# A Perceiver block on one core: scores, exponentials and values handed over by one bank of four heads, and the maxima placed otherwise

### What is the reference?

```python
q = (query @ Wq + bq).reshape(B, Nq, H, D).transpose(0, 2, 1, 3)        # 128 queries, 16 heads of 16
k = (key_value @ Wk + bk).reshape(B, Nkv, H, D).transpose(0, 2, 1, 3)   # 12544 keys
v = (key_value @ Wv + bv).reshape(B, Nkv, H, D).transpose(0, 2, 1, 3)
attn = jnp.einsum('bhqd,bhkd->bhqk', q, k) * scale
attn = jax.nn.softmax(attn, axis=-1)
x = jnp.einsum('bhqk,bhkd->bqhd', attn, v).reshape(B, Nq, Cq)
return x @ Wo + bo
```

### What does the change do?

Scores, exponentials and value products signal and wait by half a unit (one bank of `st`, four heads) instead of by a unit (two banks, eight heads). Each exponential of 128x1024 becomes two of 128x512, so `s_full` and `exp_done` count twice as fast. The b steps per double unit become 5, 4, 5, 5, 4, 5, 4 instead of 4, 4, 4, 4, 3, 7, 6 (the first chunk: 8, 8, 8, 8, 4, 5, 4 instead of 8, 8, 8, 8, 0, 7, 6), and those of the chunk after next may begin in double unit 4 instead of 5: the maxima of the next chunk are done after four of the seven double units. The place of the row step, ahead of double unit 5, stays.

```diff
-        per_pair = ((8, 8, 8, 8, 0) if c == 0 else (4, 4, 4, 4, 3)) + (7, 6)
+        per_pair = ((8, 8, 8, 8, 4) if c == 0 else (5, 4, 5, 5, 4)) + (5, 4)
...
-            limit = c + 1 if w < 5 else c + 2
+            limit = c + 1 if w < 4 else c + 2
...
-                    sp.wait_ge(sem(f"{lay}_s_full"), (c - KBUFS + 1) * UNITS)
+                    sp.wait_ge(sem(f"{lay}_s_full"), 2 * (c - KBUFS + 1) * UNITS)
...
-                        pe.wait_ge(sem(f"{lay}_exp_done"), c * UNITS + n + 1)
                         t, hf = n // 2, n % 2
                         for hh in range(8):
                             h = 8 * hf + hh
+                            if hh % 4 == 0:
+                                pe.wait_ge(sem(f"{lay}_exp_done"), 2 * (c * UNITS + n) + hh // 4 + 1)
                             last = mm(st[:, 2 * (n % 2) + hh // 4, (hh % 4) * TOK:(hh % 4 + 1) * TOK],
                                       kst[0:STACKED + 1, c % KBUFS, h, t * P:(t + 1) * P], qst[:, c % 2, h])
-                        last.then_inc(*signal(f"{lay}_s_full"))
+                            if hh % 4 == 3:
+                                last.then_inc(*signal(f"{lay}_s_full"))
...
-                        pe.wait_ge(sem(f"{lay}_exp_done"), c * UNITS + n + 3)
                         for hh in range(8):
                             h = 8 * hf + hh
                             g, j = h // 4, h % 4
+                            if j == 0:
+                                pe.wait_ge(sem(f"{lay}_exp_done"), 2 * (c * UNITS + n) + hh // 4 + 5)
...
-                        act.wait_ge(sem(f"{lay}_s_full"), c * UNITS + n + 1)
                         act.wait_ge(sem(f"{lay}_pv_done"), c * UNITS + n + 1)
-                        nc.scalar.activation(pbuf[:, n % 2],
-                                             st[:, 2 * (n % 2):2 * (n % 2) + 2].rearrange("p b k -> p (b k)"),
-                                             ACT.Exp).then_inc(*signal(f"{lay}_exp_done"))
+                        for half in range(2):
+                            act.wait_ge(sem(f"{lay}_s_full"), 2 * (c * UNITS + n) + half + 1)
+                            nc.scalar.activation(pbuf[:, n % 2, half * 512:(half + 1) * 512], st[:, 2 * (n % 2) + half],
+                                                 ACT.Exp).then_inc(*signal(f"{lay}_exp_done"))
...
-                V.memset(alpha[:, 1], 0.0).then_inc(sem(f"{lay}_exp_done"), 2)
+                V.memset(alpha[:, 1], 0.0).then_inc(sem(f"{lay}_exp_done"), 4)
```

### What does the profiler show before the change?

The page is one execution under the profiler, slowest core; times in us unless marked ns, Lnnn a source line. Parts: engine busy times, 40 slices in busy tenths (PEclk is TensorE's granted clock), DMA queues, the critical chain, the costliest instruction groups (busy, mean ns, idle before and its releaser), DMA issues.

```text
span 1333.9 us, 30134 instructions
## 1 busy us (share of the span) xinstructions
PE 1145.3 (86%) x13043; PEld 765.2 (57%) x13043; DVE 718.0 (54%) x1356; ACT 694.2 (52%) x995; POOL 202.3 (15%) x114
## 2 busy tenths in 40 slices
PE   8889999999999997617899989999999999998777
PEld 4356556655555565516796355656555555565565
DVE  2555565555556564388223555565555565564252
ACT  3356665666656656442213356566666565655322
POOL 0222212222212110000000222122221211210000
PEclk9799999999999999868999799999999999989899
DMA  9453444344334350340806644443443444340270
GB/s 217 117 129 95 111 113 112 96 100 101 99 87 112 84 164 2 120 165 0 315 2 141 150 111 112 112 111 97 100 100 90 97 112 109 73 139 2 79 261 5
DMA packets 83925, 144.90 MB, mean 109 GB/s; under 512 B 9992, under 2 KB 73360, under 8 KB 83280
## 3 DMA queue, kind: packets, MB, share of 16 engines
q1 hardware_dynamic: 82896, 142.85, 40.4%
q10 hardware_dynamic: 896, 0.12, 0.1%
HBM read 64.64 MB, written 0.15 MB: 49 GB/s over the span
## 4 chain that ended last, share of the span: by engine, by line
PE 69%; DVE 19%; ACT 6%; issue 4%; DMA 1%; SPq 0%; ACTq 0%; DVEq 0%
PE ring L542 36%; PE st L542 16%; PE ot L542 15%; DVE mpart L1257 10%; ACT work L991 2%; ACT arena L957 2%; PE ring L689 1%; DVE arena L1396 1%; PE ring L657 1%; DMA arena<-rows 1%; DMA wkv<-L_wkv 0%; SPq L386 0%; DVE mneg L1262 0%; DVE nmb L1265 0%; ACT arena L1027 0%
## 5 line engine op out<-in xcount | busy, mean ns | idle before, releaser
L1257 DVE TENSOR_REDUCE mpart<-ring 128x1 f32<-128x448 f32 x896 | 526.1, 620 | 410.9 <-PE ring L542 406.7
L991 ACT ACTIVATE work<-st 128x1024 f32<-128x1024 f32 x392 | 381.4, 1021 | 171.5 <-PE st L542 167.0
L542 PE MATMUL ring<-arena,qst 96*128 96x448 bf16 x896 | 310.4, 377 | 27.4 <-ACT arena L957 14.3
L542 PE MATMUL st<-qst,arena 97*128 97x128 bf16 x3136 | 245.4, 226 | 0.0
L542 PE MATMUL ot<-work,arena 128*17 128x128 f32 x6272 | 222.7, 279 | 21.0 <-ACT work L991 20.3
L542 PEld LDWEIGHTS st<-qst,arena 97*128 97x128 bf16 x3136 | 212.3, 101 | 44.1 <-issue 17.5
L503 POOL TENSOR_TENSOR arena<-arena 128x896 f32<-128x896 f32 x52 | 98.1, 1886 | 669.0 <-ACT arena L964 668.7
L542 PEld LDWEIGHTS ot<-work,arena 128*17 128x17 f32 x6272 | 152.5, 98 | 77.0 <-ACT work L991 38.2
L542 PEld LDWEIGHTS ring<-arena,qst 96*128 96x128 bf16 x896 | 83.0, 99 | 166.4 <-issue 74.5
L542 PE MATMUL ring<-wkv,warena 64*128 64x256 f32 (+1 forms) x784 | 154.7, 394 | 3.9 <-ACT arena L975 3.2
L542 PE MATMUL ring<-warena,wkv 128*128 128x448 f32 x448 | 153.9, 582 | 2.3 <-DMA warena<-ctxT 1.1
(11 more groups left out here) (281 smaller groups left out, 670.7 us busy)
## 6 DMA issues: line engine op xcount, KB each, us to landing
arena<-arena SPq DMA_DIRECT2D x336, 224.0 KB, 3.6
arena<-ffn_W SPq DMA_DIRECT2D x16, 1024.0 KB, 13.1
warena<-ctxT SPq DMA_DIRECT2D x28, 448.0 KB, 3.9
warena<-ctxT SPq DMA_DIRECT2D x56, 224.0 KB, 4.6
arena<-f SPq DMA_DIRECT2D x2, 4096.0 KB, 25.2
arena<-scratch_bc SPq DMA_DIRECT2D x1, 2048.0 KB, 7.1
arena<-rows SPq DMA_DIRECT2D x1, 1792.0 KB, 7.0
warena<-w_in_proj SPq DMA_DIRECT2D x1, 1024.0 KB
```

What stands on the lines that cost most here:

```text
L542: return nc.tensor.matmul(o, l, r, start=start, stop=stop, **kw)
L991: nc.scalar.activation(pbuf[:, n % 2], st[:, 2 * (n % 2):2 * (n % 2) + 2].rearrange("p b k -> p (b k)"), ACT.Exp).then_inc(*signal(f"{lay} ...
L1257: V.reduce_max(mpart[:, 2 * h + hf:2 * h + hf + 1], ring[:, BANKS[step][0], 0:HALF], AX_X).then_inc(*signal(f"{lay}_b_max"))
```

### How long did it take before?

| | before |
|---|---|
| median of 3 executions | 1334.6 us (1331.09 to 1335.19) |
| the profiled execution | 1336.05 us, span 1333.9 us |
| TensorE busy (matmul / weight load) | 86% / 57% |
| VectorE busy | 54% |
| ScalarE busy | 52% |
| chain that ended last | PE 69%, DVE 19%, ACT 6%, issue 4% |

### What was expected?

TensorE was taken to bound both attention layers, losing mostly one wait per chunk. The sum was 1334.6 - 55 - 26 - 8 + 32 + 8 = about 1285 us, range 1262 to 1309.

### What happened to the run time?

Change in run time: -3.6%.

The kernel after the change takes 1284.6 us (median of 4, 1283.7 to 1286.4); beside it the kernel before took 1332.8 us (median of 4, 1330.5 to 1335.2). The ratio is 0.964, with a 95% interval of 0.9615 to 0.9664: faster by 3.6%, 48 us. The profiled span fell from 1333.9 to 1281.9 us.

The account below looks back on a forecast made before the run.

Parts of the forecast that it names:

- 55 us of waits for the maxima: At the transpose ending a maximum (L657): queued a double unit later than its maxima, it loses about 55 us of waits.
- 26 us of slow clock: TensorE behind the transpose's wait: eight score matmuls slowed twice per chunk, about 1 us more each chunk, 26 us removed.
- the clock fall during the wait: At the transpose of the maxima: the clock falls while TensorE waits, with 0.65 granted behind the wait.
- shorter bursts would give 8 us: End of double units 5 and 6: shorter bursts of maxima give back about 8 us more.
- 32 us would be given back behind the projections: Double units 0, 2 and 3: second maximum waits for ScalarE's copy; three waits in some 24 chunks cost about 32 us.
- splitting the exponentials would cost 8 us and save little: ScalarE, 52% busy: most extra cost hidden, 8 us counted for double units 4 to 6; earlier half starts save little.
- each extra exponential would cost ScalarE 0.16 us, 62 us in all: ScalarE's split exponentials: estimated 590 ns per half against 1021 ns whole, 0.16 us per unit, 62 us over 392 units.
- The forecast slower end: All 62 us land on the chain through late ring-bank releases, clock stays low: about 1365 us; chance of slower 0.05.

### Why the prediction's total was right, and which of its steps were not

The main cause of the measured outcome is that TensorE no longer stands in front of the transpose of the new maxima. Before, it waited there 56.9 us in 26 places, and in eleven of the eighteen steady chunks that began with such a wait the clock fell behind it. After, the wait is 3.9 us in all and a steady chunk runs at a granted clock of 1.00. Moving that transpose back to right behind the last maxima, with nothing else touched, brought 46.0 us of that wait back and took the kernel from 1284.6 to 1365.4 us. Against this stand 24.6 us of new waits behind projections. The finer hand-over carries a smaller part: the new order of the maxima alone took 1305.6 us. Point by point:

- That 55 us of waits for the maxima would go: 53.0 us went (56.9 to 3.9). The double unit of work that now lies in front of the transpose, 2.7 us of TensorE's time, is long enough to hide the last reductions.
- That 26 us of slow clock would go, 1 us behind each of 26 waits: 17.8 us went in the twenty steady chunks of the two layers, in eleven of them at 1.6 us each (35.17 us at full clock, about 36.8 us at 0.95). So a fall was rarer than assumed and cost more. More went in the layers' ends, where 0.84 was granted in one interval before and 1.00 after; it is not separated. Nor did the clock fall during the wait, as the prediction has it: 1.00 was still granted from 307.50 to 309.70 us, while TensorE waited, and 0.50 from 311.20 to 314.00 us, behind it.
- That shorter bursts would give 8 us: the waits for single reductions fell by 7.6 us, from 11.3 to 3.7 us; what they were worth in time is not tested alone.
- That 32 us would be given back behind the projections, where a second maximum needs a ring bank still being copied out: the waits for those copies grew by 24.6 us, from 19.9 to 44.5 us. With one of the two maxima put ahead of each projection, 37.9 us of them went and the kernel took 1259.3 us, 25.3 us less. The mechanism held; the term was too large by 7 us of waits, and by more in time, as a wait here was worth about two thirds of its length.
- That splitting the exponentials would cost 8 us and save little, "since steady chunks hardly wait for exponentials": this step failed. It was read from a trace of the old order. In the new order double units 4 and 6 hold four maxima each and no projection, the wait for the transpose is gone, and whole-unit exponentials arrive late behind both: with the new order alone TensorE waits 35.2 us for them in 118 places and the kernel takes 1305.6 us. That the wait used to give ScalarE its time is argued from the places of the new waits. The halves bring that to 1284.6 us, 20.9 us less where 8 us more were forecast (uncertain by some 3 us: beside the one run the kernel before took 1336.0 us, beside the other 1332.8 us). With the old order kept, the halves alone brought 5.9 us.
- The order alone was in turn summed too high: without the 8 us for the split, the 55, 26 and 8 us removed and the 32 us given back make 1334.6 - 89 + 32 = 1278 us, and it measured 1305.6 us. The two errors, 28 us one way and 29 us the other, cancelled. The total came out within 1 us of the forecast by that luck.
- That each extra exponential would cost ScalarE 0.16 us, 62 us in all: its busy time on exponentials rose by 23 us. Four halves in a row took 2.06 us where two wholes took 1.94 us, so 0.06 us for each unit split. The estimate took two lone instructions and left out that they overlap: halves of 601 ns each follow one another every 0.5 us. The Trainium skill, page "ScalarE: Activation LUTs", section "What ACT_TABLE_LOAD costs", says that back-to-back ACTIVATEs overlap by about 93 ns; the trace agrees, with four of 601 ns in 2.06 us, 0.34 us less than their sum, or about 115 ns at each of three joints.

The forecast slower end, in which late bank releases keep the clock low, did not occur: behind waits of 0.38 to 0.50 us the granted clock stayed at 1.00.

### What carries over to other kernels?

A wait that an in-order engine meets once in each round can be met by queueing independent work in front of the waiting instruction, and it is worth more than its own length where the TensorE clock falls behind it: here a chunk with a wait of 1.53 us put into it became 3.23 us longer. Before costing a finer hand-over by the waits of the old trace, ask which stalls the other half of the change takes away, because those stalls may have given the handing engine its time: here the waits for whole-unit exponentials grew from 20.3 to 35.2 us once the waits for maxima were gone. With a ring of a few banks, keep to one consumer behind each burst that fills the ring with slow releases: here one maximum moved ahead of each projection was worth 25 us.

### What did the hardware show that was not expected?

The clock does not follow the length of a single wait. Behind a wait of 2.2 us, with others of 0.16 to 0.44 us in the same chunk, it fell in eleven of eighteen chunks of the kernel before (0.95; the others 1.00); with the transpose queued one double unit early, a wait of 1.53 us with others of 0.38 to 0.50 us, it fell in nearly every chunk (0.95, 0.92, 0.99, 0.95 in four successive ones); with waits of 0.38 to 0.50 us alone it stayed at 1.00. Right behind such a wait 0.50 was granted, half of full speed. In the kernel before, a window in the wait, one behind it, and two lines of the timeline behind it:

```profile
307.50:309.70 2.20, 0.04 (x1) 0.00 (x0) 2.00 (x7) 1.82 (x3) 0.24 (x1) 1.00 0.00 0
311.20:314.00 2.80, 2.80 (x20) 2.53 (x19) 1.34 (x3) 1.48 (x2) 0.14 (x1) 0.50 0.01 1
```

```profile
311.21 1.06 PE L542 MATMUL st<-qst,arena 97*128 97x128 bf16 x8
312.07 0.58 PE L542 MATMUL ring<-arena,qst 96*128 96x448 bf16 x1
```

From the start of eight scores to the start of the next instruction it is 0.86 us in the slow stretch and 0.45 us at full clock (275.98 to 276.43 us), 1.9 times as long. The Trainium skill, page "TensorE: Matmul & The Clock Gate", section "What's actually happening", describes two states, 1.2 and 2.4 GHz, and says that activity releases the throttle; the granted 0.50 and the ratio of 1.9 agree with the lower state. What decides between a wait that drops the clock and one that does not stays open here.

Waits inside a group of value products do not show as idle time of the matmuls: they stretch the group from 1.07 to 1.29 or 1.45 us while the engine counts as busy. They show ahead of the group's weight loads (0.31 us before the last eight at 301.25). This is a part of why 18.4 us of waits that vanished from the list under the old order brought 5.9 us: TensorE's busy time rose by 5.1 us between the two profiles.
